# Relation layer of a four-layer graph network: two sweeps over the edges against one

## The chip, the cores and the metric

The kernel runs on one core of a Trainium2 chip. The metric is the device time of one launch in microseconds (us). The layer that is changed is the last of four; the other three and the preparation of the tables are as before, but for a few instructions named below.

## What is computed

The graph has 3125 nodes with 128 features and 53125 edges, sorted by destination `dst`. The relation layer (`_L3` in the reference) gives each edge one of four types r, and for each type

```python
h = (x @ W[r]).reshape(N, H, D)                       # H = 4 heads, D = 32
e_src = jnp.einsum('ehd,hd->eh', h[src], attn_src[r])
e_dst = jnp.einsum('ehd,hd->eh', h[dst], attn_dst[r])
e = leaky_relu(e_src + e_dst, negative_slope=0.2)
e_max = jnp.maximum(segment_max(where(mask, e, -1e30), dst), 0.0)
e_exp = where(mask, exp(e - e_max[dst]), 0.0)
e_sum = segment_sum(e_exp, dst)
out_rel = segment_sum(e_exp / (e_sum[dst] + 1e-8) * h[src], dst)
```

The sum of the four `out_rel`, a bias and x goes through a layer norm. The maximum per node, type and head has to be known before the first exponential of that node is taken.

## The kernel before

Edges lie in 416 tiles of 128, on the partitions; a step m takes G = 8 tiles, and there are M = 52 steps, each with four pairs of tiles (HALF = 4). A pair's nodes lie in a window of GW = 3 groups of GN = 8 nodes, V = 24 nodes. `relation_tables` (L2287) makes `h_table`, one row of ROW = 132 numbers for each node and type (128 of h and 4 of e_src), and `ed_table` with e_dst in three bf16 parts. Then the layer walks the 52 steps twice.

First sweep, `relation_scores` (L1687). POOL gathers a step's rows by eight indirect DMAs (`gather_rows`, L651) into one of two buffers; SP loads the indices, the nodes and types of the edges as rows (`rel_row`, `mixed`) and the four windows of `ed_table`, and writes the gathered rows to HBM again (`spill`, L1749). PE looks up the windows with 24 matmuls on a turned one-hot (L1824), each giving 17 columns for an edge: 4 types by 4 heads and a constant. DVE keeps the edge's own type (`relation_select`, L1673 and L1676), adds e_src (`total`, L1892), and makes `slope`, `gated`, `e` (L1894 to L1900) and its three parts (L1907 to L1913). For the maxima PE turns these tags (L1832, eight transposes), ACT copies them (L1806), and PE spreads them against the one-hots of node and type into PSUM (L1841, six matmuls of 512 columns): value minus a huge number for an edge that is not the node's. DVE reduces that in two instructions over 1536 elements each (`half_maxima`, L1919) and joins each result to `top` at an offset known only at run time (L1927); `load_groups` (L1680, the load itself in L1682) reads two such offsets from SBUF into registers of DVE ahead of every two joins. Then `top` is turned, split and stored as `top_table` (L1942 to L1951), and a new block begins with POOL clearing the accumulators.

Second sweep, `relation_edges` (L1954). SP reads the rows back from `spill` and windows of `top_table`; PE looks up (L2040) as before, DVE selects and takes the gap to the maximum (L2081, L2086), ACT makes `power` = exp(-gap), and POOL makes `placed` (L2013) and the messages `msg` = rows times `power` (L2007). DVE builds the one-hots `hot` (L2075) and `typed` (L2077, 768 elements), PE sums into PSUM with 16 matmuls for z (L2050) and 16 for the messages (L2055, f32, 96 columns), and DVE adds the four windows to `z` and `acc` in SBUF (L2095, L2098), at offsets from a `load_groups` of four values.

The order on an engine is the order in which `passes_loop` (L604) is given its stages, each with a lag in steps; its loop holds two steps, since buffers alternate. Between engines only semaphores order the work. An engine takes its instructions in order: a register load, a wait or a branch stands in the same queue as the arithmetic behind it.

## Time and profile before

| | |
|---|---|
| three runs of the kernel | 2719.59, 2720.02 and 2724.94 us, median 2720.02 |
| profiled execution | 2731.82 us |
| its span, first to last instruction | 2730.1 us |
| mean granted TensorE clock | 0.614 |
| busy in the span | PE 1908.9 (70%), DVE 1737.2 (64%), POOL 1480.0 (54%), ACT 968.0 (35%) |

The profiled execution lies 11.80 us above the median. The relation layer fills the time from about 1770 us to the end; its first sweep runs to about 2320 us, the second to about 2642 us, and the work on nodes ends the span. Busy shares over the whole span mix four layers with different limits, so the two sweeps are to be read by windows of their own.

### The profile page before, as it was taken

What the parts mean: (1) busy time and instruction counts of PE and PEld (TensorE: products, weight loads), DVE (VectorE), ACT (ScalarE), POOL (GpSimd) and SP (SyncE); (2) the same over time, 40 slices, a digit from 0 to 9 for tenths busy, and PEclk for the clock granted to TensorE, in tenths of its full rate; (3) what the DMA queues carried; (4) which work ended last, traced back from release to release, by engine and by line L of the source; (5) the groups of instructions that cost most, each with busy time, mean ns of one, the idle gap of its engine ahead of it and who ended that gap; (6) DMA issues with size and microseconds to landing.
All of it is one profiled execution on the core that took longest, in us unless ns stands there. A gap on an engine that the chain in (4) does not pass through costs nothing. (4 is left out here: it accounts for less than half of the span.)

```text
span 2730.1 us, 48707 instructions
## 1 busy us (share of the span) xinstructions
PE 1908.9 (70%) x12117; PEld 1345.8 (49%) x12117; DVE 1737.2 (64%) x4374; ACT 968.0 (35%) x1867; POOL 1480.0 (54%) x1442
## 2 busy tenths in 40 slices
PE   3899999987467676656599996444444444499973
PEld 1788878774345454434355654212222221499861
DVE  5777777775666666666743323356666666367668
ACT  2665655643633333332576674201011010111110
POOL 2777777755377777776301000177777775444442
PEclk9555565555755556665799998755555555555555
DMA  4343334325121121111756561544344343233310
GB/s 136 117 116 112 115 112 115 112 86 180 57 57 56 56 56 55 56 55 46 267 184 187 174 216 54 114 114 120 116 115 119 115 117 97 69 114 111 109 64 24
DMA packets 194259, 293.02 MB, mean 107 GB/s; under 512 B 83623, under 2 KB 133154, under 8 KB 193942
## 3 DMA queue, kind: packets, MB, share of 16 engines
q1 hardware_dynamic: 147606, 182.31, 21.4%
q0 software_dynamic: 46592, 109.98, 14.7%
q8 instruction: 28, 0.46, 0.1%
q14 instruction: 33, 0.27, 0.0%
HBM read 224.20 MB, written 67.93 MB: 107 GB/s over the span
## 5 line engine op out<-in xcount | busy, mean ns | idle before, releaser
L651 POOL DMA_INDIRECT rows<-row_table,idx x416 | 411.4, 989 | 170.5 <-issue 131.9
L651 POOL DMA_INDIRECT rows<-h_table,idx x416 | 401.6, 965 | 135.8 <-issue 130.4
L651 POOL DMA_INDIRECT kv<-kv_table,idx x416 | 398.9, 959 | 136.0 <-issue 135.6
L764 PE MATMUL ps_a<-key_hot,low_hot 128*128 128x396 bf16 (+1 forms) x832 | 327.2, 575 | 142.3 <-DVE grid L773 142.1
L1625 PE MATMUL ps<-t,counts 128*128 128x384 bf16 x1875 | 310.4, 330 | 25.9 <-DVE t L1638 19.6
L1602 ACT ACTIVATE counts<-raw,scale 128x2560 bf16<-128x2560 uint8 (+1 forms) x105 | 228.6, 2196 | 95.4 <-PE ps L1625 91.0
L764 PEld LDWEIGHTS ps_a<-key_hot,low_hot 128*128 128x128 bf16 x832 | 107.9, 141 | 308.1 <-DVE grid L773 160.3
L1625 PEld LDWEIGHTS ps<-t,counts 128*128 128x128 bf16 x1875 | 184.2, 98 | 152.6 <-ACT counts L1602 18.8
L750 ACT ACTIVATE apart<-iota_lo,lows 128x128 f32<-128x128 f32 x832 | 254.4, 388 | 3.4
L740 DVE TENSOR_SCALAR key_hot<-iota,keys 128x396 bf16<-128x396 int16 (+1 forms) x832 | 244.3, 364 | 12.9
L1806 ACT ACTIVATE tagged_t<-ps_b 12x1024 bf16<-12x1024 bf16 x52 | 52.7, 1014 | 516.7 <-PE ps_b L1832 516.7
L754 ACT ACTIVATE low_hot<-apart 128x1024 bf16<-128x1024 f32 x104 | 109.9, 1057 | 337.2 <-PE ps_a L764 335.1
L1841 PE MATMUL ps_m<-tagged_t,spread 76*128 76x512 bf16 x312 | 151.7, 625 | 103.6 <-ACT tagged_t L1806 66.1
L2055 PE MATMUL ps_s<-typed,msg 128*128 128x96 f32 x832 | 194.0, 428 | 13.7 <-POOL msg L2007 13.7
L942 PE MATMUL ps_q<-q_win,hot_t 36*128 36x128 f32 x832 | 176.9, 395 | 20.9 <-ACT hot_t L920 13.4
L2055 PEld LDWEIGHTS ps_s<-typed,msg 128*128 128x128 f32 x832 | 181.4, 331 | 18.9 <-POOL msg L2007 17.3
L1919 DVE TENSOR_REDUCE best<-ps_m 128x6 f32<-128x1536 f32 x104 | 181.7, 1747 | 0.1
L942 PEld LDWEIGHTS ps_q<-q_win,hot_t 36*128 36x128 f32 x832 | 161.7, 295 | 26.9 <-issue 18.7
L952 PEld LDWEIGHTS ps_s<-hot,msg 128*128 128x128 f32 x832 | 169.7, 301 | 9.2 <-issue 9.2
L1824 PE MATMUL ps_q<-win,hot_t 24*128 24x17 bf16 x1248 | 41.9, 172 | 187.4 <-DVE gated L1896 154.3
L1393 DVE TENSOR_TENSOR pre<-rows,ps_e 128x1024 f32<-128x1024 f32 x52 | 63.5, 1222 | 161.2 <-DMA rows<-row_table,idx 156.2
L1659 DVE TENSOR_REDUCE total<-ps 128x512 f32<-128x1536 f32 (+1 forms) x21 | 33.3, 1587 | 201.5 <-PE ps L1625 201.5
(355 smaller groups left out, 3224.7 us busy)
## 6 DMA issues: line engine op xcount, KB each, us to landing
raw<-a_bytes SPq DMA_DIRECT2D x90, 640.0 KB, 4.1
spill<-rows SPq DMA_DIRECT2D x52, 528.0 KB, 2.7
rows<-spill SPq DMA_DIRECT2D x52, 528.0 KB, 3.7
a_bytes<-grid SPq DMA_DIRECT2D x6, 1792.0 KB, 15.2
a_bytes<-grid SPq DMA_DIRECT2D x6, 1408.0 KB, 13.2
kv<-kv_table,idx POOLq DMA_INDIRECT x416
rows<-row_table,idx POOLq DMA_INDIRECT x416, 2.5
rows<-h_table,idx POOLq DMA_INDIRECT x416
```

What stands on the lines that cost most here:

```text
L651: pool.indirect_dma_start(rows[:, j, :], None, table, bass.IndirectOffsetOnAxis(idx[:, j:j + 1], 0)).then_inc(rows_in, 16)
L740: last = dve.tensor_scalar(a.key_hot[k][u][:, j, :], r.iota16[:, 0:a.width], a.keys[k][:, u * QE + j:u * QE + j + 1], None, ALU.is_equal)
L750: last = act.activation(a.apart[:, j * P:(j + 1) * P], r.iota_lo[:, :], ACT.Square, bias=a.lows[k][:, j:j + 1])
L754: act.activation(a.low_hot[k][:, :], a.apart[:, :], ACT.Relu, bias=1.0, scale=-1.0).then_inc(a.low_done, 1)
L764: last = pe.matmul(a.ps[u][:, 0:a.width], a.low_hot[k][:, (u * QE + j) * P:(u * QE + j + 1) * P], a.key_hot[k][u][:, j, :], start=j == 0, ...
L942: last = pe.matmul(ps_q[:, j * P:(j + 1) * P], hot_t[k][:, j * P:(j + 1) * P], q_win[k][:, j // QE, :], start=True, stop=True)
L952: pe.matmul(ps_s[k][:, u * QV:(u + 1) * QV], msg[k][:, j, :], hot[k][:, j, :], start=j % QE == 0, stop=j % QE == QE - 1)
L1602: act.activation(counts[i][:, :, 0:width * P], plane, ACT.Copy, scale=scale[:, :]).then_inc(cast_done, 1)
L1625: last = pe.matmul(to[:, j * CHUNK:j * CHUNK + PARTS * P], counts[i][:, s_, j * P:(j + 1) * P], t[apply % 2][:, i * RING + s_, :], start=i ...
L1841: last = pe.matmul(ps_m[half][:, g * CHUNK:(g + 1) * CHUNK], spread[:, g, :], tagged_t[k][:, half * CHUNK:(half + 1) * CHUNK], start=True, ...
L1919: dve.tensor_reduce(best[k][:, :, half * 2:half * 2 + 2], ps_m[half][:, :].rearrange("p (g u e) -> p g u e", g=GW, u=2), AX.X, ALU.max).th ...
L2055: last = pe.matmul(ps_s[k][:, u * R * V:(u + 1) * R * V], msg[k][:, j, :], typed[k][:, j, :], start=j % 2 == 0, stop=j % 2 == 1)
```

## The change

`relation_scores` and `relation_edges` become one function, `relation_sweep`, with one loop (`sweep_loop`). At a tick t DVE, PE and ACT work on five steps at once: look-up for t, scores and tags for t-1, maxima for t-2, the look-up of the maxima and exponentials for t-3, messages and sums for t-4. Since the edges are sorted, a node's maximum is complete two steps after its last edge; preparation now works out whether that holds (`late`), and asks for three rounds of the sweep in place of one where it doesn't. The loop holds four ticks for the ring of four row buffers (SLOTS); four ticks before it and four behind it are written out, 56 ticks in all.

- Rows stay in the ring until the messages are made. The spill, its reading back, `top_table`, the second load of `rel_row` and the second look-up of 24 matmuls by window are gone, and so are the steps between the sweeps.
- Look-ups are by type: a row of the window is a node and type, 96 partitions of 12 columns. `relation_select`, `gated` and the constant column go. `typed_row`, made in preparation, is broadcast to 96 partitions.
- The maximum of an edge's node is found by `find` on PE: 24 matmuls of `member`, the spread one-hot that ACT makes from PSUM (`members`, six Relu of 128x512), against `tall_parts`, which DVE makes from `top` (`make_tall`, eight small instructions).
- DVE reduces each spread matmul of 512 columns apart: six reductions a step.
- Messages and `placed` go from POOL to DVE; POOL has the gathers alone. The one-hot `typed` goes from DVE to ACT (`typed_hot`: eight Square of 128x144 and a Relu of 128x1152).
- Sums are by quad: two windows of 36 nodes for four tiles each, so 8 matmuls of 144 columns and 8 of 36, and two additions each to `z` and `acc`. ACT clears the accumulators.
- The offsets lie ready in tables; DVE loads four values for `top` at the head of a tick (`top_starts`), four again for `make_tall` (`tall_starts`), and two for the sums (`sum_starts`).

The diff's core (the stage list of each engine is at the end of its part):

```diff
+SLOTS = 4
+SPAN = 1 << 12
...
-            link(dve.tensor_scalar(count[:, 2:3], count[:, 1:2], 1.5, 1.0, ALU.is_gt, ALU.add))
+            macro = pair_rf[:, :, :].rearrange("p (m u) k -> p k m u", u=HALF)
+            dve.tensor_reduce(first[:, :], macro[:, 0, :, :], AX.X, ALU.min)
+            link(dve.tensor_reduce(last_group[:, :], macro[:, 1, :, :], AX.X, ALU.max))
+            dve.tensor_tensor(late[:, 0:M - 2], last_group[:, 0:M - 2], first[:, 2:M], ALU.is_ge)
...
+            link(dve.tensor_scalar(count[:, 2:3], again[:, :], 2.0, 1.0, ALU.mult, ALU.add))
...
+            with engine.Fori(head // SLOTS, M // SLOTS) as i:
+                for k in range(SLOTS):
+                    for lag, stage in stages:
+                        m = i * SLOTS + (k - lag)
+                        stage(m, (k - lag) % SLOTS, pairs + (i * (SLOTS // 2) + (k - lag) // 2), steps[lag] + m, q, c)
+            for t in range(M, M + reach):
+                tick(t)
...
+def relation_sweep(nc, d, r):
...
+            def load(m, s, pair, step, q, c):
...
-                groups = load_groups(nc, sp, mybir.EngineType.SP, r, m, 0, HALF)
+                sp.dma_start(typed_row[k][:, :], d["typed_row"][bass.ds(m * (G * P), G * P)].partition_broadcast(V * R)).then_inc(rel_in[k], 16)
+                bases = load_starts(nc, mybir.EngineType.SP, node_base, m, 0, HALF, NP - 1)
                 sp.wait_ge(look_done, free(step))
...
-                    sp.dma_start(win[k][:, u, :], d["ed_table"][bass.ds(base, V), :]).then_inc(win_in[k], 16)
+                    sp.dma_start(win[k][:, u, :], d["ed_table"][bass.ds(bases[u], V), :].rearrange("v (r c) -> (v r) c", r=R)).then_inc(win_in[k], 16)
...
-            def spill(m, k, pair, step, q):
-                sp.wait_ge(rows_in[k], rows_count(m, k))
-                sp.dma_start(d["spill"][bass.ds(m * P, P), :], rows[k][:, :, :].rearrange("p g f -> p (g f)")).then_inc(spill_out[k], 16)
...
+            def gather(m, s, pair, step, q, c):
...
-                pool.wait_ge(add_done, free(step))
-                pool.wait_ge(spill_done, free(step))
...
+                pool.wait_ge(msg_done, step + 1)
+                gather_rows(pool, rows[s], d["h_table"], idx[k], rows_in[s], ticket)
...
+            def members(m, s, pair, step, q, c):
+                act.wait_ge(find_done, free(step))
+                for i in range(UNITS):
+                    half, g = divmod(i, GW)
+                    act.wait_ge(best_done, step * UNITS + (i + 5))
+                    act.activation(member[s % 2][:, g, half * CHUNK:(half + 1) * CHUNK], ps_m[(s * UNITS + i) % 4][:, :], ACT.Relu,
+                                   bias=1.0, scale=10.0 / BIG).then_inc(member_done, 1)
...
+            def typed_hot(m, s, pair, step, q, c):
+                k = s % 2
...
+                act.activation(shift[k][:, :], typed_quad[:, bass.ds(m * G, G)], ACT.Copy, scale=-1.0).then_inc(shift_in, 1)
+                act.wait_ge(shift_in, done(step))
+                for j in range(G):
+                    last = act.activation(apart[:, j, :], typed_window, ACT.Square, bias=shift[k][:, j:j + 1])
+                last.then_inc(apart_done, 1)
...
+            def exps(m, s, pair, step, q, c):
+                k = s % 2
+                act.wait_ge(gap_done, step + (SLOTS + 1))
+                act.activation(fall[k][:, :, :], gap[k][:, :, :], ACT.Relu).then_inc(fall_done, 1)
...
+            sweep_loop(act, r, ((tag_copy_done, 2), (member_done, 4), (shift_in, 2), (apart_done, 2), (typed_done, 2), (fall_done, 2), (exp_done, 2)),
+                       [(2, members), (3, typed_hot), (1, copy_tags), (3, exps)],
...
+            def spread_first(m, s, pair, step, q, c):
                 pe.wait_ge(tag_copy_done, done(step))
                 pe.wait_ge(mis_done, done(step))
-                for half in range(2):
-                    pe.wait_ge(best_done, step * 2 + (half + 1))
+                spread_units(s, step, range(4))
+
+            def spread_last(m, s, pair, step, q, c):
+                spread_units(s, step, range(4, UNITS))
+
+            def find(m, s, pair, step, q, c):
+                k = s % 2
+                pe.wait_ge(tall_done, done(step))
...
+                pe.wait_ge(member_done, step * UNITS + (UNITS + 4))
+                ahead = min(2, M - 1 - m) if isinstance(m, int) else 2
+                pe.wait_ge(own_done, step + (ahead + 3))
+                for j in range(G):
...
                     for g in range(GW):
...
+                        last = pe.matmul(found[:, j, :], member[k][:, g, j * P:(j + 1) * P],
+                                         tall_parts[k][:, (j // 2) * GW + g, :, :].rearrange("p n h -> p (n h)"), start=g == 0, stop=g == GW - 1)
+                last.then_inc(find_done, 1)
...
+            def sums(m, s, pair, step, q, c):
...
+                for j in range(G):
+                    u = j // QE
+                    pe.matmul(ps_s[k][0:RH, (2 * R + u) * QV:(2 * R + u + 1) * QV], placed[k][:, j, :, :].rearrange("p r h -> p (r h)"),
+                              hot[k][:, j, :], start=j % QE == 0, stop=j % QE == QE - 1)
+                pe.wait_ge(msg_done, step + (SLOTS + 1))
...
+                for j in range(G):
+                    u = j // QE
+                    last = pe.matmul(ps_s[k][:, u * R * QV:(u + 1) * R * QV], msg[k][:, j, :], typed[k][:, j, :], start=j % QE == 0, stop=j % QE == QE - 1)
+                last.then_inc(seg_done, 1)
...
+            sweep_loop(pe, r, ((look_done, 2), (tag_turn_done, 2), (spread_done, 2 * UNITS), (find_done, 2), (seg_done, 2)),
+                       [(2, spread_first), (2, spread_last), (4, sums), (3, find), (0, look_up), (1, turn_tags)])
...
+            def scores(m, s, pair, step, q, c):
                 dve.wait_ge(look_done, done(step))
-                relation_select(dve, r, look[:, :, 0:RH], picked, m, step, mul_done, pick_done, tmp)
...
+                own = r.e[:, bass.ds(m * G, G), :]
+                dve.tensor_tensor(own, own, look[:, :, :], ALU.add).then_inc(own_done, 1)
+                dve.wait_ge(own_done, done(step))
+                dve.wait_ge(rows_in[s], slot_count(m, s))
+                dve.tensor_tensor(total[:, :, :], rows[s][:, :, P:ROW], own, ALU.add).then_inc(add_done, 1)
                 dve.wait_ge(add_done, done(step))
...
+                dve.wait_ge(gap_done, step + 1)
+                dve.scalar_tensor_tensor(score[s][:, :, :], total[:, :, :], 0.2, total[:, :, :], ALU.mult, ALU.max).then_inc(score_done, 1)
...
-            def half_maxima(m, k, step, q, half):
+            def half_maxima(m, s, step, half):
...
-                dve.wait_ge(spread_done, step * 2 + (half + 5))
-                dve.tensor_reduce(best[k][:, :, half * 2:half * 2 + 2], ps_m[half][:, :].rearrange("p (g u e) -> p g u e", g=GW, u=2),
...
-                groups = load_groups(nc, dve, mybir.EngineType.DVE, r, m, half * 2, 2)
...
+                for g in range(GW):
+                    i = half * GW + g
+                    dve.wait_ge(spread_done, step * UNITS + (i + 2 * UNITS + 1))
+                    dve.tensor_reduce(best[k][:, g, half * 2:half * 2 + 2], ps_m[(s * UNITS + i) % 4][:, :].rearrange("p (u e) -> p u e", u=2),
+                                      AX.X, ALU.max).then_inc(best_done, 1)
+                dve.wait_ge(best_done, step * UNITS + ((half + 1) * GW + 4))
...
+            def top_starts(m, s, pair, step, q, c):
+                starts_of[2] = load_starts(nc, mybir.EngineType.DVE, top_base, m, 0, HALF, GX - GW)
+
+            def tall_starts(m, s, pair, step, q, c):
+                starts_of[3] = load_starts(nc, mybir.EngineType.DVE, top_base, m, 0, HALF, GX - GW)
+
+            def sum_starts(m, s, pair, step, q, c):
+                starts_of[4] = nc.values_load_multi_w_load_instructions(quad_base[0:1, bass.ds(m * 2, 2)], engines=[mybir.EngineType.DVE], min_val=0, max_val=NP - 1)[1]
...
+            def make_tall(m, s, pair, step, q, c):
...
+                dve.wait_ge(part_done, step * HALF + (3 * HALF + later))
...
                 for u in range(HALF):
...
+                    last = dve.tensor_tensor(tall[:, u * GW:(u + 1) * GW, :], bc(top[:, bass.ds(starts_of[3][u], GW)], 2, [P, GW, H3]),
+                                             bc(own_head[:, :], 1, [P, GW, H3]), ALU.mult)
+                last.then_inc(tall_order, 1)
+                hi, mid, lo = (tall_parts[k][:, :, n, :] for n in range(PARTS))
+                dve.wait_ge(tall_order, step * 3 + 1)
+                dve.wait_ge(find_done, free(step))
+                dve.tensor_copy(hi, tall[:, :, :]).then_inc(tall_order, 1)
+                dve.wait_ge(tall_order, step * 3 + 2)
+                dve.tensor_tensor(mid, tall[:, :, :], hi, ALU.subtract)
+                dve.tensor_tensor(tall_rest[:, :, :], tall[:, :, :], hi, ALU.subtract).then_inc(tall_order, 1)
+                dve.wait_ge(tall_order, step * 3 + 3)
+                dve.tensor_tensor(lo, tall_rest[:, :, :], mid, ALU.subtract).then_inc(tall_done, 1)
...
+            def gaps(m, s, pair, step, q, c):
+                k = s % 2
+                dve.wait_ge(find_done, done(step))
+                if not isinstance(m, int) or m + 3 < M:
+                    dve.wait_ge(look_done, step + 6)
+                dve.tensor_reduce(peak[:, :, :], found.rearrange("p g (n h) -> p g h n", h=H3), AX.X, ALU.add).then_inc(peak_done, 1)
+                dve.wait_ge(peak_done, done(step))
+                known = r.peak[:, bass.ds(m * G, G), :]
+                dve.tensor_tensor(known, known, peak[:, :, :], ALU.max).then_inc(known_done, 1)
+                dve.wait_ge(known_done, done(step))
+                dve.wait_ge(fall_done, free(step))
+                dve.tensor_tensor(gap[k][:, :, :], known, score[s][:, :, :], ALU.subtract).then_inc(gap_done, 1)
...
+            def make_hot(m, s, pair, step, q, c):
+                dve.wait_ge(seg_done, free(step))
+                rel = r.quad_rel[:, bass.ds(m * G, G)]
+                dve.tensor_tensor(hot[s % 2][:, :, :], bc(window, 1, [P, G, QV]), bc(rel, 2, [P, G, QV]), ALU.is_equal).then_inc(hot_done, 1)
...
+            def messages(m, s, pair, step, q, c):
+                k = s % 2
+                dve.wait_ge(exp_done, done(step))
+                dve.wait_ge(seg_done, free(step))
+                dve.tensor_tensor(placed[k][:, :, :, :], bc(r.type_hot[:, bass.ds(m * G, G), :], 3, [P, G, R, H3]),
                                   bc(power[k][:, :, :], 2, [P, G, R, H3]), ALU.mult).then_inc(place_done, 1)
...
+                dve.tensor_tensor(msg[k][:, :, :].rearrange("p g (h c) -> p g h c", h=H3),
+                                  rows[s][:, :, 0:P].rearrange("p g (h c) -> p g h c", h=H3),
+                                  power[k][:, :, :].unsqueeze(3).to_broadcast([P, G, H3, P // H3]), ALU.mult).then_inc(msg_done, 1)
...
+            sweep_loop(dve, r, [(semaphore, 2) for semaphore in two] + [(msg_done, SLOTS), (gap_done, SLOTS)],
+                       [(2, top_starts), (2, first_maxima), (4, messages), (0, turned_hot), (3, tall_starts), (2, last_maxima), (3, make_tall), (1, scores), (4, sum_starts),
+                        (1, split), (1, mismatch), (3, make_hot), (3, gaps), (4, accumulate)], next_pass, next_cycle)
```

The order of DVE's instructions shows where the register loads lie. Before, in the first sweep (two joins of maxima, with ISA and REGISTER_ALU the sequencer's own instructions):

```order
L1927 TENSOR_TENSOR top_9493<-top_9493,best_9493 128x3
L1918 REGISTER_ALU
L1919 TENSOR_REDUCE best_9493<-ps_m_9493 128x3x2
L1682 ISA
L1682 TENSOR_LOAD pair_group
L1682 ISA x4
L1923 REGISTER_ALU
L1925 REGISTER_ALU
L1927 ISA
L1927 TENSOR_TENSOR top_9493<-top_9493,best_9493 128x3
L1925 REGISTER_ALU
```

The load of two values stands behind a reduction of 1536 elements. Before, in the second sweep, the load of four values stands behind the one-hot `typed`:

```order
L2075 TENSOR_TENSOR hot_11420<-ps_w,group_rel 128x192
L2077 TENSOR_TENSOR typed_11420<-ps_w,typed_rel 128x768
L1682 TENSOR_LOAD pair_group
L1682 ISA x8
L2090 REGISTER_ALU
L2094 ISA
L2095 ISA
L2095 TENSOR_TENSOR z<-z,ps_s_11420 16x24
```

In the changed kernel DVE's tick begins like this, behind the last addition of the tick ahead:

```order
L2162 TENSOR_TENSOR z<-z,ps_s_9506 16x36
L2164 REGISTER_ALU
L2165 REGISTER_ALU
L2165 TENSOR_TENSOR acc_9505<-acc_9505,ps_s_9506 128x4x36
L1688 ISA
L1688 TENSOR_LOAD top_base
L1688 ISA x8
L2079 ISA
L2082 ISA
L2083 TENSOR_REDUCE best_9506<-ps_m_9506 128x2
```

What stands ahead of the load now is the addition to `acc` of 144 elements. The second load of four values stands behind the messages and the turned one-hot:

```order
L2150 TENSOR_TENSOR msg_9506<-rows_9506,power_9506 128x1024
L2041 ISA
L2042 ISA
L2043 TENSOR_SCALAR hot_t_9506<-typed_row_9506,look_rung 96x1024
L1688 ISA
L1688 TENSOR_LOAD top_base
L1688 ISA x8
L2082 REGISTER_ALU
L2083 TENSOR_REDUCE best_9506<-ps_m_9506 128x2
```

It is new, and stands ahead of the second half of the reductions. The load of two values for the sums stands between `score` and its parts:

```order
L2059 REGISTER_ALU
L2060 SCALAR_TENSOR_TENSOR score_9506<-total 128x32
L2099 ISA
L2099 TENSOR_LOAD quad_base
L2099 ISA x4
L2068 TENSOR_SCALAR tagged_9506<-score_9506 128x8x4
L2069 ISA
L2070 TENSOR_TENSOR rest<-score_9506,tagged_9506 128x32
```

There it follows an instruction of 32 elements that waits for `total`.

## Rows read from the trace of the kernel before

**Rows 1.** windows of the two sweeps: busy PE, PEld, DVE, ACT, POOL, PEclk
```profile
1771.00:2320.00 549.00, 249.21 (x1976) 110.47 (x1976) 365.05 (x939) 52.73 (x52) 401.58 (x416) 0.50 0.39 114
2350.00:2640.00 290.00, 269.80 (x2912) 254.10 (x2912) 195.04 (x668) 36.88 (x154) 118.60 (x104) 0.50 0.35 108
```

**Rows 2.** the gathers of rows, source line L651
```profile
L651 POOL DMA_INDIRECT rows<-h_table,idx x416: 951/955/1164, 1771.1 to 2303.6; - x139
```

**Rows 3.** timeline of one step of the second sweep, all engines
```profile
2500.74 3.73 PE L2055 MATMUL ps_s<-typed,msg 128*128 128x96 f32 x16
...
2503.37 0.95 DVE L2077 TENSOR_TENSOR typed<-ps_w,typed_rel 128x768 f32<-128x768 f32 x1
...
2504.40 0.81 PE L2040 MATMUL ps_q<-win,hot_t 24*128 24x17 bf16 x24
...
2505.28 0.17 DVE L2095 TENSOR_TENSOR z<-z,ps_s 16x24 f32 x1 [0.96 <-PE ps_s L2055]
2505.48 0.25 DVE L2098 TENSOR_TENSOR acc<-acc,ps_s 128x96 f32 x1
```

**Rows 4.** timeline of one step of the first sweep, DVE
```profile
2015.54 0.47 DVE L1881 TENSOR_SCALAR hot_t<-rel_row,look_rung 24x1024 bf16<-24x1024 int16 x1 [0.55 <-issue]
...
2018.49 0.19 DVE L1896 TENSOR_TENSOR gated<-slope,ps_q 128x32 f32<-128x32 f32 x1
2018.88 0.19 DVE L1900 TENSOR_TENSOR e<-e,gated 128x32 f32 x1 [0.21 <-DVE gated L1896]
...
2020.56 1.74 DVE L1919 TENSOR_REDUCE best<-ps_m 128x6 f32<-128x1536 f32 x1
2022.62 0.39 DVE L1927 TENSOR_TENSOR top<-top,best 128x3 f32 x2 [0.32 <-DVE best L1919]
```

**Rows 5.** DVE's sequencer (DVEq), load of four values, second sweep, from 2502
```profile
L1682 DVEq FUSED_REGOPS  x5: 75/183/211, 2503.1 to 2504.5; - x5
...
L1682 DVEq SEQ_ASSERT  x4: 23/23/33, 2503.9 to 2504.7; - x4
...
L1682 DVEq TENSOR_LOAD <-pair_group x1: 355/355/355, 2503.2 to 2503.2; - x1
```

**Rows 6.** the same, load of two values, first sweep, from 2012
```profile
L1682 DVEq FUSED_REGOPS  x3: 77/183/192, 2012.6 to 2013.6; - x3
...
L1682 DVEq TENSOR_LOAD <-pair_group x1: 524/524/524, 2012.7 to 2012.7; - x1
```

**Rows 7.** groups of DVE instructions by line and shape
```profile
L883 DVE TENSOR_TENSOR msg<-kv,const 128x1024 f32<-128x1024 f32 x52 | 63.5, 1221 | 17.3 <-ACT const L929 17.3
...
L867 DVE TENSOR_TENSOR hot<-const,rel 128x288 f32<-128x288 f32 x52 | 23.4, 451 | 0.0
...
L2086 DVE TENSOR_REDUCE gap<-terms 128x32 f32<-128x160 f32 x52 | 16.6, 320 | 4.1
...
L1676 DVE TENSOR_REDUCE picked<-tmp 128x32 f32<-128x128 f32 x52 | 14.9, 286 | 1.8
...
L1673 DVE TENSOR_TENSOR tmp<-ps_q,type_hot 128x128 f32<-128x128 f32 x52 | 14.1, 271 | 0.1
```

**Rows 8.** groups of PE and ACT instructions by line and shape
```profile
L750 ACT ACTIVATE apart<-iota_lo,lows 128x128 f32<-128x128 f32 x832 | 254.4, 388 | 3.4
...
L1841 PE MATMUL ps_m<-tagged_t,spread 76*128 76x512 bf16 x312 | 151.7, 625 | 103.6 <-ACT tagged_t L1806 66.1 <-DVE best L1919 37.5
...
L1832 PE MATMUL ps_b<-ident,tagged 128*76 128x128 bf16 x416 | 55.6, 315 | 33.6 <-DVE tagged L1913 33.6
...
L1806 ACT ACTIVATE tagged_t<-ps_b 12x1024 bf16<-12x1024 bf16 x52 | 52.7, 1014 | 516.7 <-PE ps_b L1832 516.7
...
L2311 ACT ACTIVATE out<-ps 128x512 f32<-128x512 f32 x25 | 14.9, 597 | 23.2 <-PE ps_a L2305 23.2
```

**Rows 9.** DVE timeline: first total and last acc of the layer
```profile
1782.73 0.19 DVE L1892 TENSOR_TENSOR total<-rows,picked 128x32 f32<-128x32 f32 x1 [4.70 <-DMA rows<-h_table,idx]
...
2641.49 0.26 DVE L2098 TENSOR_TENSOR acc<-acc,ps_s 128x96 f32 x1
```

More of the change, by code:

```diff
@@ L217, in _ @@
             dve.memset(r.eps[:, :], EPS)
+            dve.memset(r.nothing[:, :], 0)
             link(dve.memset(zero[:, :], 0.0))
@@ new lines, in sweep_loop, with tick @@
+def sweep_loop(engine, r, credits, stages, each_pass=None, each_cycle=None, start_cycle=None):
+    count = engine.value_load(r.passes[0:1, 0:1], min_val=1, max_val=PASS_MAX)
+    rounds = engine.value_load(r.passes[0:1, 2:3], min_val=1, max_val=3)
+    lags = sorted({lag for lag, _ in stages})
+    nothing = {lag: engine.value_load(r.nothing[0:1, lag:lag + 1], min_val=0, max_val=1) for lag in lags}
+    for semaphore, n in credits:
+        engine.sem_inc(semaphore, n)
+    reach = max(lag for lag, _ in stages)
+    head = -(-reach // SLOTS) * SLOTS
+    with engine.Fori(0, rounds) as c:
+        if start_cycle is not None:
+            start_cycle(c)
+        before = engine.snap(c * count)
+        with engine.Fori(0, count) as q:
+            n = engine.snap(before + q)
+            pairs = engine.snap(n * (M // 2))
+            steps = {lag: engine.snap(n * M + nothing[lag]) for lag in lags}
+            def tick(t):
+                for lag, stage in stages:
+                    m = t - lag
+                    if 0 <= m < M:
+                        stage(m, m % SLOTS, pairs + m // 2, steps[lag] + m, q, c)
+            for t in range(head):
+                tick(t)
+            with engine.Fori(head // SLOTS, M // SLOTS) as i:
+                for k in range(SLOTS):
+                    for lag, stage in stages:
+                        m = i * SLOTS + (k - lag)
+                        stage(m, (k - lag) % SLOTS, pairs + (i * (SLOTS // 2) + (k - lag) // 2), steps[lag] + m, q, c)
+            for t in range(M, M + reach):
+                tick(t)
+            if each_pass is not None:
+                each_pass(n, q)
+        if each_cycle is not None:
+            each_cycle(c)
@@ L1690, in relation_scores @@
+def relation_sweep(nc, d, r):
     with Memory(nc) as mem:
         idx = mem.two("idx", [P, G], I32)
-        type_f, typed = mem.sb("type_f", [P, T]), mem.sem("typed")
-        rows = mem.two("rows", [P, G, ROW])
-        rel_row = mem.two("rel_row", [V, G * P], I16)
+        typed_set = mem.sem("typed_set")
+        rows = [mem.sb(f"rows{n}", [P, G, ROW]) for n in range(SLOTS)]
+        typed_row = mem.two("typed_row", [V * R, G * P], I16)
         mixed = mem.two("mixed", [MIX, G * P], I16)
-        hot_t = mem.two("hot_t", [V, G * P], BF16)
@@ L1697, in relation_scores @@
-        win = mem.two("win", [V, HALF, PARTS * LC], BF16)
-        tmp = mem.sb("tmp", [P, G, H3, R])
-        picked, total, slope, gated, rest = (mem.sb(n, [P, G, H3]) for n in ("picked", "total", "slope", "gated", "rest"))
+        hot_t = mem.two("hot_t", [V * R, G * P], BF16)
+        win = mem.two("win", [V * R, HALF, PARTS * H3], BF16)
+        total, rest = mem.sb("total", [P, G, H3]), mem.sb("rest", [P, G, H3])
+        score = [mem.sb(f"score{n}", [P, G, H3]) for n in range(SLOTS)]
         tagged = mem.two("tagged", [P, G, TAG], BF16)
@@ L1807, in _ @@
[L1807 to L1811 removed]
+                act.wait_ge(spread_done, step * UNITS + UNITS)
+                act.activation(tagged_t[s % 2][TAG0:TAG, :], ps_b[TAG0:TAG, :], ACT.Copy).then_inc(tag_copy_done, 1)
```

505 lines of the change are left out of this document (217 added, 288 removed).

## The prediction

> **What bounds the kernel now.** I first cut the relation layer out of the span by windows. In the 549 us of the first sweep POOL is busy 401.58 us, DVE 365.05 and PE 249.21 [rows 1]. None is full, yet the 416 gathers start from 1771.1 to 2303.6 us, one every 1.283 us [rows 2]: the first sweep goes by POOL's gathers, about 10.27 us a step, while DVE works 365.05 / 52 = 7.02 us a step and waits for rows. In the second sweep PE is busy 269.80 of 290 us, and DVE 195.04, or 3.75 us a step [rows 1]; the 16 matmuls of the messages alone take 3.73 us, and DVE waits for them at `z` [rows 3]. A step there costs 5.5 us, by PE. The granted clock is 0.50 in both, the level of 1.2 GHz, also where PE is busy 93% of the time, so I forecast no gain from a better clock.
>
> So two sweeps with different limits cost 10.27 + 5.5 = 15.8 us a step. From the first `total` to the last `acc` the layer takes 1782.73 to 2641.75, 859.0 us, or 16.5 us a step with the passage between the sweeps [rows 9]. The change lays the two over one another. POOL's 10.27 us then hide everything that takes less, and the question is what DVE needs in one tick, for it gets the work of both sweeps and the messages of POOL.
>
> **DVE's tick, its arithmetic.** Before: 7.02 + 3.75 = 10.77 us. Removed: selection .27 + .29 and the second selection with its reduction .27 + .32 [rows 7], `gated` .19 [rows 4], `typed` .95 [rows 3], one of two turned one-hots .47 [rows 4]; sums by quad are two pairs of additions for four: 4 x (.17 + .25) [rows 3] less 2 x (.18 + .30) is .72. Together 3.5. (.30 is 144 elements by the line through 160 elements at .320 and 1024 at 1.221 [rows 7], 1.042 ns an element and .153 us fixed.) Added: messages 1.22 and `placed` .27 by the same shapes [rows 7]; six reductions of 512 elements at .69 by that line are 4.14 for two of 1.74 [rows 4], so .66; `make_tall`, eight instructions of 12 to 48 elements, .17 to .20 each, 1.5; the three instructions behind `find` .25 + .19 + .19; one-hot of 288 for 192 elements, .45 [rows 7] against .35 by the line, .10. Together 4.4. Sum 11.7 us of arithmetic.
>
> Between instructions: one with a wait of its own starts .03 to .04 behind its predecessor where the sequencer is ahead (`acc` at 2505.48 behind `z`, 2505.28 + .17 [rows 3]), and .21 behind where it isn't (`e` behind `gated` [rows 4]). I count 16 such hand-overs at .04, two joins to `top` at .32 [rows 4], three starts at .21: 1.9 us. A loop branch is a fourth of .55 [rows 4], as the loop now holds four ticks: .15. So DVE needs 13.6 to 13.8 us without its register loads.
>
> **The register loads.** A load of four values occupies DVE's sequencer from 2503.1 to 2504.7: the TENSOR_LOAD .355, then .183 and .023 for each value, 1.65 us in all [rows 5]. One of two values takes .524 and its three FUSED_REGOPS, about 1.2 us [rows 6]. Nothing behind it is issued meanwhile. Before, each stood behind a long instruction: the one of four behind `typed` (.95), those of two behind a reduction of 1.74 us, after which `top` is only .32 late [rows 3, 4]. In the changed order two have no such cover:
> - `top_starts`, behind an addition of .30: it begins as that is issued. 1.65, plus the waits behind it, less what is left of the addition: 1.7 us exposed.
> - `tall_starts`, behind messages and turned one-hot: the latter is issued while messages (1.22) run, so 1.22 + .47 - 1.65 would cover it all if issued at once; the waits between let it begin about 1 us into them. I take .45 exposed.
> - `sum_starts`, behind `score`, which is issued only when `total` is done: 1.24 less the .19 of `score`, with the wait behind it, 1.2 us exposed.
>
> Sum 3.35, and a tick of P = 13.8 + 3.35, with .15 for waits of one engine on another, **17.3 us**.
>
> One rule speaks otherwise here. The Trainium skill, in "Runtime: NRT & Kernel Launch", section "Instruction fetch mechanics", has a TENSOR_LOAD at "~200 ns/register even for bulk"; by that alone four values would be .8 us and two .4, and P about 15.1. The trace agrees on the part for each value (.183 + .023 [rows 5]) and adds .35 to .55 ahead of it, and the time of the rows counts in my sum.
>
> **The other engines in that tick.** ACT: six Relu at .597 (3.6), eight Square at about .31 in a train (254.4 / 832 [rows 8]), so 2.5, a Relu over 1152 elements 1.2, the copy 1.01, four small ones 1.0: 9.3 us. POOL: gathers 10.27, the messages gone. PE: spreads 6 x .49 (151.7 / 312 [rows 8]), sums, eight of 144 columns and eight of 36 in place of 32 of 96 and 24: by columns 3.73 x 1152/1536 + .6 = 3.4 to 4.0, look-up .81 [rows 3], transposes 8 x .134 = 1.07 [rows 8], find .8 to 3.2, together 9 to 12. For `find` the bounds are the look-up with as many matmuls and 17 columns, .81 us [rows 3], and 24 transposes of 128 columns, 3.2; with 12 columns the first is near, and I take .9. All lie under 17.3. The chain over engines from the last part of the tags: turn 1.07, copy 1.01, spread .63 and hand-overs .45 is 3.15 us [rows 8]; tags are done at about 12.9 in the tick, so the next tick's first reduction could start at 16.1, under the load. It is hidden, but by 1.2 us only. SP's traffic falls: spill and reload go, `typed_row` for 96 partitions (192 KB) comes. All of it costs nothing while a tick is 17 us against 10.27 of gathers.
>
> **The sum.** Setting up costs 3 us more before the first `total` (1785.7). The first three steps go by gathers, to 1816.5. Then 48 ticks of 17.3 are 830.4: 2646.9. The four ticks written out at the end shrink as stages run out: 7 us are left of the tick then running, and 13, 8.8 and 7.1 us for the rest, 36 in all by the parts above: 2682.9. Steps at the end of the pass 2.7: 2685.6 against 2641.75, +43.9. Preparation has nine short dependent instructions more, +2.5 us. Together +46.5. Against the profiled execution, 2731.8 + 46.5 = 2778.3; it lay 11.8 above the median of the runs, so by the median **2766 us**. Break-even is at P = 17.3 - 46.5/48 = 16.33 us: one microsecond of a tick in seventeen. About 0.2% (5.4 us) is what a measurement of this kernel can tell from no change, .11 us of a tick.
>
> **Rivals.**
> - *The loads are hidden* (faster, .22). If DVE's sequencer runs further ahead than I read, or only the part of each value counts (4 x .206 [rows 5], so .8 us exposed at the first load, none at the second and .35 at the third: 1.15 in place of 3.35), P is 15.1 and the median 2659; if nothing is exposed, the chain of PE and ACT takes over: tags at 11.25, plus 3.15 is 14.4, and the median 2627. The rule of the Trainium skill's page "Runtime: NRT & Kernel Launch" would come out as the first of these. For the rival: z came only .58 after its load's end at 2504.7 though other code stands between [rows 3, 5], so part of what I charge is code that the change drops. Against: the idle before `top` and `hot_t` [rows 4] shows that the sequencer does hold DVE up. It decides below P = 16.33: it needs 1 of the 3.35 us. With partial hiding the time is 2680 to 2715.
> - *find is a long wait* (slower still, .13). At 3.2 us, PE goes from the last `own` at 10.2 through find and look-up to 14.3, `gaps` starts .8 to .9 late, P is 18.1 and the median 2804. For it: f32 values in three bf16 parts make new weights for every matmul. Against: the look-up's 24 weight loads fit in .81.
> - *Each small sequencer instruction costs more in the longer tick* (.10): 37 arithmetic instructions each with waits; at .05 more each P is 19, the median 2848.
> - *The change runs three rounds, not one* (.01): a node's window open over more than two steps. 53125 edges on 3125 nodes are 17 a node, and a step of 1024 holds some 60 nodes, so none should span three steps; it would add two sweeps of 48 x 17.3 + 50, some 880 us each.
>
> **How the numbers follow.** My forecast, P from 16.5 to 18.0 us (2728 to 2800), has .49; its own middle is 2766. The rival of hidden loads has .22, and .05 lies between, within 0.2% of no change; find .13, slow sequencer .10, three rounds .01. The range leaves out the fully hidden loads (2627, 2659; about .12) below, and the last two's tails above: 2680 to 2850. Faster .22, same .05, slower .73.
>
> **What would show it.** In the changed profile: gathers with slack and POOL idle between steps; no spill; DVE idle of 1.7 us before the first reduction of a tick (L2083), .4 before the fourth, 1.2 before the first part of the tags (L2068), with no other engine as the cause; PE at clock 0.50; 48 ticks of 17.3 us. Wrong would be: those idles under half, a tick under 16.3, or DVE waiting at L2083 for PE, or ahead of `gaps` for `find`, by more than a few tenths. If DVE's arithmetic per tick is not 11.7 us within .6, the sum of the first part is at fault, not the loads.

## The result, and the profile after

Five runs of the changed kernel take 2733.81 to 2742.95 us, median 2736.99, against 2722.9 for five of the kernel before: ratio 1.0058, 95% interval 1.0039 to 1.0076. It is slower, by 14 us and not by the 46 forecast; the measured time is inside the stated range, but the loss that I put a number on was three times too large. The profiled execution takes 2742.95 us (11.1 more than the profiled one of before), its span 2741.0.

The windows view of the 48 ticks of the loop (start and end, length, busy us of PE, PEld, DVE, ACT, POOL, granted clock, DMA share, GB/s) and the gathers:

```profile
1812.00:2618.00 806.00, 499.51 (x4511) 353.29 (x4507) 535.98 (x1776) 425.20 (x912) 371.50 (x381) 0.59 0.21 48
```
```profile
L667 POOL DMA_INDIRECT kv<-kv_table,idx x416: 942/947/1110, 66.8 to 592.2; - x139
L667 POOL DMA_INDIRECT rows<-row_table,idx x416: 940/945/1984, 737.2 to 1268.3; - x139
L667 POOL DMA_INDIRECT rows<-h_table,idx x416: 938/945/1425, 1762.6 to 2607.2; - x139
```

Against [rows 1] POOL is no longer the busiest engine, and no other engine is near full: DVE, the busiest, works 536 of 806 us. A loop of four ticks takes 67.4 us, 16.9 a tick, and the gathers of the relation layer spread over 845 us against 533 [rows 2]. The reader should ask what DVE does with the other third. Its timeline over one inner tick, from the last addition of the tick ahead to the first reduction of the next:

```profile
2238.08 0.30 DVE L2165 TENSOR_TENSOR acc<-acc,ps_s 128x144 f32 x1
...
2239.90 1.89 DVE L2083 TENSOR_REDUCE best<-ps_m 128x2 f32<-128x512 f32 x3 [1.52 <-PE ps_m L1960]
2242.01 0.46 DVE L2089 TENSOR_TENSOR top<-top,best 128x3 f32 x2 [0.23 <-DVE best L2083]
...
2244.66 1.88 DVE L2083 TENSOR_REDUCE best<-ps_m 128x2 f32<-128x512 f32 x3 [0.23 <-issue]
...
2250.80 0.18 DVE L2068 TENSOR_SCALAR tagged<-score 128x32 bf16<-128x32 f32 x1 [1.15 <-issue]
...
2255.81 1.88 DVE L2083 TENSOR_REDUCE best<-ps_m 128x2 f32<-128x512 f32 x3 [1.52 <-PE ps_m L1960]
```

From reduction to reduction that is 15.91 us. The three idles of 1.52, .23 and 1.15 us stand where the three register loads are. The first is put down to PE's spread matmul. The rows of DVE's sequencer, which issues its instructions (DVEq), tell otherwise (shortest/median/longest ns, first and last start):

```profile
L1688 DVEq FUSED_REGOPS  x5: 64/183/190, 2238.1 to 2239.4; - x5
...
L1688 DVEq SEQ_ASSERT  x4: 23/23/23, 2238.8 to 2239.6; - x4
...
L1688 DVEq TENSOR_LOAD <-top_base x1: 345/345/345, 2238.2 to 2238.2; - x1
```
```profile
2238.32 1.88 PE L1960 MATMUL ps_m<-tagged_t,spread 76*128 76x512 bf16 x4 [1.27 <-ACT tagged_t L1894]
```

The four spreads run from 2238.32 in 1.88 us, so the first is there at about 2238.8. The load ends at 2239.6, and .3 us of the sequencer's own steps behind it the reduction starts. The wait on PE is the one that the profile names, but it had long been satisfied.

What the forecast had far too low is at the head of each fourth tick, behind the loop's branch:

```profile
2207.25 1.88 DVE L2083 TENSOR_REDUCE best<-ps_m 128x2 f32<-128x512 f32 x3 [4.41 <-issue]
```
```profile
L1720 DVEq COMPARE_BRANCH  x1: 63/63/63, 2202.6 to 2202.6; - x1
...
L1720 DVEq FUSED_REGOPS  x1: 104/104/104, 2205.4 to 2205.4; - x1
```

Between the loop's branch and the first instruction behind it lie 2.7 us in which DVE's sequencer shows nothing; then comes the load. The tick with the branch takes 18.9 us from reduction to reduction (2255.81 to 2274.68). From `total` to `total` the four ticks of a loop take 16.5, 15.8, 16.1 and 19.1 us, so the one with the branch is 3.0 us longer than the mean of the others. In the profile's table of queues (packets, MB, share of 16 engines) the code that is fetched has grown from 33 packets on q14 and 28 on q8 to

```profile
q14 instruction: 93, 0.76, 0.1%
q8 instruction: 31, 0.51, 0.1%
```

The packets of q14 come at the branches too: one begins 1.0 to 1.3 us behind each of the eleven branches that are taken (the twelfth leaves the loop, and .04 us follow it). In the window from this branch to the next instruction, 2202.6 to 2205.4:

```profile
q14 instruction: 1, 0.01, 0.8%
```

In the first sweep of the kernel before, the same view from 1850 to 2290 us has no instruction packet at all. DVE's loop body has 458 instructions, counted with its ISA rows and without ten rows of semaphores. The two bodies before had 111 and 92; their branch has .24 us behind it, and stands in an idle of .55 us [rows 4].

### The profile page after: what moved, and what is told of

It is laid out like the page before. It is cut to its first block and busy times, and to the rows that moved or that the text cites. A ratio compares the mean times of both kernels' runs of the same rounds, so it can differ in the third digit from the quotient of the medians.

```text
span 2741.0 us, 48615 instructions
## 1 busy us (share of the span) xinstructions
PE 1895.8 (69%) x12113; PEld 1327.9 (48%) x12113; DVE 1755.4 (64%) x4707; ACT 1352.8 (49%) x2645; POOL 1337.1 (49%) x1337
## 3 DMA queue, kind: packets, MB, share of 16 engines
q1 hardware_dynamic: 142667, 130.38, 16.1%
## 5 line engine op out<-in xcount | busy, mean ns | idle before, releaser
L667 POOL DMA_INDIRECT rows<-row_table,idx x416 | 400.3, 962 | 170.7 <-issue 131.5
L1901 ACT ACTIVATE member<-ps_m 128x512 bf16<-128x512 f32 x312 | 186.2, 597 | 292.4 <-DVE best L2083 292.3
L2083 DVE TENSOR_REDUCE best<-ps_m 128x2 f32<-128x512 f32 x312 | 196.1, 684 | 132.2 <-PE ps_m L1960 69.5
L1960 PE MATMUL ps_m<-tagged_t,spread 76*128 76x512 bf16 x312 | 160.7, 620 | 159.6 <-ACT member L1901 93.2
L1996 PE MATMUL ps_s<-typed,msg 128*128 128x144 f32 x832 | 199.2, 426 | 0.0
L958 PE MATMUL ps_q<-q_win,hot_t 36*128 36x128 f32 x832 | 162.5, 371 | 19.4 <-ACT hot_t L936 13.1
L1960 PEld LDWEIGHTS ps_m<-tagged_t,spread 76*128 76x128 bf16 x312 | 37.3, 120 | 268.5 <-ACT member L1901 166.1
L1378 PEld LDWEIGHTS ps_s<-hot,msg 128*128 128x128 f32 x832 | 152.3, 272 | 17.4 <-issue 13.7
L958 PEld LDWEIGHTS ps_q<-q_win,hot_t 36*128 36x128 f32 x832 | 147.4, 271 | 24.7 <-issue 19.1
```

What stands on the lines that cost most here:

```text
L667: pool.indirect_dma_start(rows[:, j, :], None, table, bass.IndirectOffsetOnAxis(idx[:, j:j + 1], 0)).then_inc(rows_in, 16)
L958: last = pe.matmul(ps_q[:, j * P:(j + 1) * P], hot_t[k][:, j * P:(j + 1) * P], q_win[k][:, j // QE, :], start=True, stop=True)
L1378: last = pe.matmul(ps_s[k][:, u * QV:(u + 1) * QV], msg[k][:, j, :], hot[k][:, j, :], start=j % QE == 0, stop=j % QE == QE - 1)
L1901: act.activation(member[s % 2][:, g, half * CHUNK:(half + 1) * CHUNK], ps_m[(s * UNITS + i) % 4][:, :], ACT.Relu, bias=1.0, scale=10.0 / B ...
L1960: pe.matmul(ps_m[(s * UNITS + i) % 4][:, :], spread[:, g, :], tagged_t[s % 2][:, half * CHUNK:(half + 1) * CHUNK], start=True, stop=True). ...
L1996: last = pe.matmul(ps_s[k][:, u * R * QV:(u + 1) * R * QV], msg[k][:, j, :], typed[k][:, j, :], start=j % QE == 0, stop=j % QE == QE - 1)
```

## The experiments

Each was timed against the kernel before on its own chip; I compare ratios, and .1% is 2.7 us. The changed kernel's ratio is 1.0058.

**late_top** changes one place of DVE's order; `half_maxima` is split into reductions and joins for it.

```diff
-                       [(2, top_starts), (2, first_maxima), (4, messages), ...
+                       [(2, first_maxima), (2, top_starts), (2, first_tops), (4, messages), ...
```

> The load of four values for the joins to top (top_starts) is moved from the head of DVE's tick to behind the third reduction. Theory A (the load itself holds back the first reduction, though the trace names a spread matmul of PE as releaser: the load's last sequencer instruction lies at 2239.6, the reduction starts at 2239.90, the spread matmul had begun at 2238.32): an inner tick goes from 15.9 to about 15.3 us, and the first tick behind the loop's branch loses about 1.5 us more; 36 x .6 + 12 x 1.5 is 40 us, 2697 us. Theory B (PE's spread releases the reduction, as the row of waits says): no gain, and up to .3 us a tick lost at the joins, 2735 to 2750 us.

Measured: 2707.69 us, ratio .9955 (.9940 to .9970), 28 us less than the change, where theory A had 40. PE as releaser (theory B) would have given nothing; it falls. The ticks:

```profile
2235.64 1.89 DVE L2083 TENSOR_REDUCE best<-ps_m 128x2 f32<-128x512 f32 x3 [0.58 <-PE ps_m L1960]
2238.38 0.47 DVE L2092 TENSOR_TENSOR top<-top,best 128x3 f32 x2 [0.86 <-DVE best L2083]
...
2253.68 1.89 DVE L2083 TENSOR_REDUCE best<-ps_m 128x2 f32<-128x512 f32 x3 [2.97 <-issue]
```

The idle ahead of the reduction is .58 us now, and here PE really is what it waits for; but .63 of it comes back at the joins, where the load isn't fully covered by one reduction of .69. From `total` to `total` four ticks take 64.8 us for 67.4: 1.4 less in the tick with the branch, .8 in the one behind it and .4 in the other two together, not the .6 in each that I expected.

**sum_hidden** moves the load of two values from behind `score` to behind the sixth reduction.

```diff
-                       ... (2, last_maxima), (3, make_tall), (1, scores), (4, sum_starts),
+                       ... (2, last_maxima), (4, sum_starts), (2, last_tops), (3, make_tall), (1, scores),
```

> The load of two values for the sums is moved from behind score to behind the sixth reduction. Theory A (a register load costs what it holds the sequencer for, less the instruction it hides under): the idle of 1.14 us ahead of the tags goes, at most .3 comes back at the joins, 48 x (.9 to 1.1), so 2684 to 2694 us. Rival: the tick is held by something that does not start from the tags (PE or ACT); then DVE only waits 1.1 us longer elsewhere, 2732 to 2740 us.

Measured: 2687.98 us, ratio .9882 (.9866 to .9899), 48 us less than the change: 1.0 us a tick, of the idle of 1.15. The joins pay nothing for it, and the tags follow `score` at once:

```profile
2235.17 0.46 DVE L2092 TENSOR_TENSOR top<-top,best 128x3 f32 x2 [0.22 <-DVE best L2083]
...
2237.87 0.19 DVE L2060 SCALAR_TENSOR_TENSOR score<-total 128x32 f32<-128x32 f32 x1
2238.10 0.18 DVE L2068 TENSOR_SCALAR tagged<-score 128x32 bf16<-128x32 f32 x1
```

**body12** lengthens the loop.

```diff
-            with engine.Fori(head // SLOTS, M // SLOTS) as i:
-                for k in range(SLOTS):
+            body = 12 if head else SLOTS
+            with engine.Fori(0, (M - head) // body) as i:
+                for k in range(head, head + body):
...
```

> The loop on PE, ACT and DVE holds twelve ticks and runs four times, in place of four ticks and twelve times. Theory A (the 4.4 us of idle on DVE once in four ticks are a taken branch of a body of 458 instructions, whose first instruction comes 2.7 us behind it): eight of twelve such idles shrink to the 1.5 to 1.9 us of the other ticks, 8 x 3.2 is 26 us less, 2711 us. Rival (it comes with the ring of four buffers, each fourth tick): still twelve idles of 4.4 us, 2737 us. A third case: code three times as long is fetched late in sequence, slower than 2740 us.

Measured: 2716.39 us, ratio .9983 (.9969 to .9996), 20 us less than the change, where I expected 26: eight taken branches fewer, 2.5 us each. In its trace only every twelfth tick is long (19.2 to 19.4 us from `total` to `total`, the others 15.7 to 16.6), so the long tick belongs to the branch and not to the ring of four. Behind each branch that is left DVE pauses as it did, and now PE and ACT pause too:

```profile
L1721 PEldq COMPARE_BRANCH  x1: 3526/3526/3526, 2178.4 to 2178.4; - x1
...
L1721 DVEq COMPARE_BRANCH  x1: 73/73/73, 2180.6 to 2180.6; - x1
...
L1721 ACTq COMPARE_BRANCH  x1: 58/58/58, 2180.8 to 2180.8; - x1
...
L1721 DVEq FUSED_REGOPS  x1: 104/104/104, 2183.4 to 2183.4; - x1
L1721 ACTq FUSED_REGOPS  x1: 133/133/133, 2183.6 to 2183.6; - x1
```

In the loop of four ticks, where PE's body has some 460 instructions and ACT's some 140, PE's branch itself took .22 us (COMPARE_BRANCH) and ACT went on .2 us behind its own. With twelve ticks, some 1380 and 410 instructions, PE's branch takes 3.5 to 4.0 us and ACT pauses for 2.5 to 2.8. What these new pauses cost no run isolates.

**all12, all4 and all24** have both loads moved, with loop bodies of 12, 4 and 24 ticks.

> All three at once. Theory A: the sum of the three less what they share, about 36 + 50 + 15, so 2625 to 2645 us; a tick of 14.2 to 14.6 us, by DVE's 13.0 us of arithmetic with short idles or by the chain turn, copy, spread behind the tags. Theory B: only the gain of the load for the sums and of the branch, 2660 to 2690 us.

> Both loads moved, with the loop of four ticks as in the changed kernel. In the version with twelve ticks the first tick of a loop body takes 16.7 us against 14.4 for the others, for the 2.7 us between DVE's branch and the next instruction. Theory A (each taken branch of this long body costs that once): eight branches more at 2.3 us, 2629 + 18 = 2647 us. Rival (the body's length does not matter, other causes shaped the 12-tick result): 2629 us.

> Both loads moved, loop of 24 ticks, run twice. Theory A: two branches fewer than with twelve ticks, 4 to 5 us less, 2624 us. Rival (straight code is fetched too slowly and its length costs): over 2632 us.

Measured: 2629.21 us (.9671, .9652 to .9690), 2653.63 (.9721, .9705 to .9738) and 2628.95 (.9637, .9621 to .9653). all12 is 105 us below the change, and the three single gains sum to 96, which is the same within their intervals: they add up. Against all12, four ticks a body cost .50% or 14 us where I expected 18, and 24 ticks save .34% or 9 where I expected 5; the medians of all12 and all24 read alike only because the chips differ. In the three traces the ticks with a taken branch are the only ones of the 48 over 16 us (16.5 to 16.8), the rest 14.0 to 14.8.

**pool_msg12** is all12 with one part of the change undone: `messages`, with `placed`, moves from DVE back to POOL, ahead of the gathers.

```diff
-            sweep_loop(pool, r, (), [(0, gather)], reset)
+            sweep_loop(pool, r, ((msg_done, SLOTS), (place_done, 2)), [(4, messages), (0, gather)], reset)
```

> The version with both loads moved and twelve ticks in the loop (2629 us), and in addition messages and placed back on POOL, ahead of its gathers. On DVE 1.5 us of arithmetic go: a tick of 14.3 us becomes 12.8 if DVE is what bounds it, and POOL then has 10.3 of gathers and 2.3 of messages, 12.6, nearly as much: 48 x 1.5 is 72 us less, 2557 us; with POOL and DVE waiting for one another in turn 13.3 us a tick, 2580 us. Rival (the chain over PE and ACT bounds the tick at 14.3): no gain, 2625 to 2635 us.

Measured: 2620.19 us, ratio .9623 (.9601 to .9645): 13 us less than all12 by the ratios, where 1.5 us of DVE's work in each tick would be 72. Neither case of mine was right, and the trace shows where it went:

```profile
2188.03 1.91 POOL L1891 TENSOR_TENSOR msg<-rows,power 128x1024 f32<-128x1024 f32 x1
...
2190.93 0.48 DVE L2054 TENSOR_SCALAR hot_t<-typed_row,look_rung 96x1024 bf16<-96x1024 int16 x1
...
2192.53 1.89 DVE L2094 TENSOR_REDUCE best<-ps_m 128x2 f32<-128x512 f32 x3 [1.12 <-issue]
```

The messages on DVE, 1.22 us long, had been the cover of `tall_starts`, the second load of four. Without them it lies bare for 1.12 us.

**pool_loads12** is pool_msg12 with that load behind the sixth reduction and the load for the sums behind the one-hot `hot`.

```diff
-  ... (0, turned_hot), (3, tall_starts), (2, last_maxima), (4, sum_starts), (2, last_tops), ... (3, make_hot), (3, gaps)
+  ... (0, turned_hot), (2, last_maxima), (3, tall_starts), (2, last_tops), ... (3, make_hot), (4, sum_starts), (3, gaps)
```

> Messages on POOL, twelve ticks; the load for make_tall moves from behind the turned one-hot, where it stands without the cover of the messages and costs 1.12 us of idle, to behind the sixth reduction, and the load of two for the sums to behind the one-hot hot. Theory A (the 1.5 us of arithmetic saved were given back to that load): the 1.12 us go, up to .6 comes back at the joins and .2 at the peak: 48 x .3 to .8, 2582 to 2606 us. Rival (POOL's gathers and messages, 12.6 us, and the chain over PE and ACT hold the tick at 14.3): 2616 to 2624 us.

Measured: 2567.51 us, ratio .9411 (.9395 to .9426), 58 us below pool_msg12, more than the 14 to 38 expected: in the tick shown .65 us of idle are left of the load for the sums (.7 in most ticks), and those of the joins are .41 and .23. It is the fastest kernel here, 161 us below the kernel before:

```profile
2182.01 0.26 DVE L2151 TENSOR_REDUCE peak<-ps_q 128x32 f32<-128x96 f32 x1 [0.65 <-issue]
...
2186.10 0.47 DVE L2103 TENSOR_TENSOR top<-top,best 128x3 f32 x2 [0.41 <-DVE best L2094]
...
2189.16 0.47 DVE L2103 TENSOR_TENSOR top<-top,best 128x3 f32 x2 [0.23 <-DVE best L2094]
```

**The layers ahead.** In the profiles the block of `relation_scores` began at 1757.33 us, that of `relation_sweep` at 1742.61, though the layers before have the same code. Four runs ask why.

> The kernel before, unchanged, profiled once more. In the five profiles of changed kernels one gather instruction of the two first layers, whose code is the same, takes 940/946 ns (shortest, median) against 951/956 in the one profile of the kernel before, and the gathers of row_table end at 1265 to 1272 us against 1284. If that is the change's doing, this profile shows 951/956 and about 1284 again; if it is chance of one execution, it can show 940/946 and 1270.

> The changed kernel with the tensor spill declared in HBM, at its old place, and never used. Theory C (tables lie elsewhere in HBM without it, which shortens the gathers of the unchanged layers): gathers at 951/956 again, layers ahead of the relation layer some 10 us longer, 2745 to 2750 us. Rival (a shift of the tiles in SBUF, or the program of POOL itself): 940/946, 2730 to 2740 us.

> The kernel before with the changed kernel's small tile of 8 integers on one partition declared, which shifts all tiles behind it in SBUF. If the shift makes the difference of the gathers: 940/946 and 2706 to 2712 us. If not: 951/956 and 2717 to 2724 us.

> The kernel before with the change's part of the preparation alone: typed_row is made and stored, and the chain that looks for late maxima is worked out (here its result asks for one more round if it is set, which these data do not). Theory: nine short instructions and a store cost 2 to 3 us, 2725 us, and the gathers stay at 951/956 ns. Rival (the extra store, one more transfer of SP, is what makes the gathers of the first layers shorter): 940/946 ns, and 2714 to 2718 us.

Measured: before_again 2719.13 us in one run; after_spill 2739.22 (1.0056, 1.0038 to 1.0073), as the change; before_tile 2723.06 (1.0006, .9995 to 1.0017); before_prep 2723.8 (.9981, .9971 to .9990), not the 2.5 us more that I expected of the added preparation. The preparation itself is longer in its trace, as the first gather starts at 67.7 us for 64.8 in before_again; where the time comes back the runs don't show. The gathers of the kernel before, profiled once more:

```profile
L651 POOL DMA_INDIRECT kv<-kv_table,idx x416: 952/957/1137, 64.8 to 595.0; - x139
L651 POOL DMA_INDIRECT rows<-row_table,idx x416: 951/955/2002, 738.5 to 1274.7; - x139
```

The second line ended at 1284.2 in the first profile, and those of the relation layer began at 1760.9 us in place of 1771.1, so some 10 us of the difference was one execution's chance. But the duration is no chance: 951/955 or 951/956 in all four profiles of a kernel with two sweeps, 940/944 or 940/945 in each of the ten with one, where those gathers end at 1264 to 1272 us. An unused spill tensor, the shift of a tile and the added preparation are not the cause. What is stays open.

## Why the prediction was wrong in size

The place was right: DVE, with its register loads laid bare. The sign was right by luck. Break-even was put at a tick of 16.33 us; the mean tick is 16.8, but the ticks without a branch take 16.1, and with the forecast .15 for the branch that is 16.3, at break-even or just below it. The change is slower than the kernel before only by what its branches cost over their forecast. Two steps of the sum carry most of the miss: the layers ahead, put at +2.5 us, and the tick, where the branch was put far too low and the other terms together about 1 us too high. In us of the profiled executions (before, 859.0 from the first `total` to the last `acc`):

| step of the prediction | forecast | measured |
|---|---|---|
| layers ahead of the relation layer | +2.5 | -14.7 |
| block start to the first `total` (25.4 before) | 28.4 | 31.8 |
| first to fourth step after | 30.8 | 37.5 |
| 48 ticks | 830.4 | 806.1 |
| rest, to the last `acc` | 36 | 30.9 |
| steps behind it | +2.7 | +3.8 |
| together against before | +46.5 | +11.1 |

- **The layers ahead**, for which the prediction had only the preparation's +2.5 us, missed 17 us. 10 of them were in the execution that I took for the kernel before, and I had placed it 11.8 above the median without asking in which layer; against before_again the block begins 4.5 us earlier and not 14.7, and the whole is +23.6. In the profiled executions the end of the issue of the `ed_table` store is followed by the next block after 8.0 us in place of 11.4, which I had not priced and no run explains. The gathers of the first two layers, also unexplained, are the other difference seen.
- **DVE's arithmetic.** Forecast 11.7 us, 11.2 busy in the tick of 15.9. Within the bound that I gave.
- **Register loads exposed**: forecast 1.7, .45 and 1.2, measured 1.52, .23 (.04 to .4 by the tick) and 1.15, so 2.9 for 3.35. late_top and sum_hidden confirm the first and the third as cause, 28 and 48 us. The second load is covered nearly whole.
- **Hand-overs between DVE's instructions**: 1.9 forecast, 1.8 are left when arithmetic and loads are taken from the 15.9, so the rival of a slow sequencer falls; so does that of three rounds, as there are 52 `total` in the trace.
- **Head and tail.** I had the first three steps go by gathers, 10.27 us each; they took 10.3, 13.0 and 14.2, while DVE gets the work of one more stage with each. The tail was 5 us shorter than its parts.
- **Waits of one engine on another**: .15 forecast, none in the inner tick; the chain by turn, copy and spread stayed hidden, and `find` took .76 us, at the lower bound, so that rival falls.
- **The loop's branch.** ".15 a tick" was a fourth of the .55 that the old loop shows. I took a row from a body of about 100 instructions for one of 458. Measured: the tick with the branch is 3.0 us over the mean of the other three, .75 a tick, and body12 gives 2.5 us for a branch taken away, .6 a tick. The term was put at a fourth or a fifth of its size. The eleven branches taken cost 28 us by body12 and 33 by the trace, more than the 14 that the change loses: with eight of them gone, and nothing else altered in the code, body12 is at .9983. Its size also hid that the other terms together, 17.15 us, were 1.0 above the 16.1 of the ticks without a branch, and 1.25 above the 15.9 of the tick shown.
- **The clock**: I expected a granted clock of 0.50; the mean over the 48 ticks is 0.59, and 0.61 in the tick shown. As nothing waits for PE in that tick it can't have given much, but no run isolates it.

The Trainium skill, "Runtime: NRT & Kernel Launch", section "Instruction fetch mechanics", says that a taken branch whose target lies outside the instruction pages at hand must fetch it before execution goes on. The trace agrees as far as it shows: 2.7 us between branch and next instruction, with a packet of code begun in each such pause, and 60 more packets on q14 in all. The price of a register in the same section of the Trainium skill stood in the prediction as a rival, and that one the trace corrects: 183 + 23 ns a value agree with its 200, but a load of four values adds about 345 ns ahead of them and one of two about 530.

The rival of hidden loads was the wrong reading for the kernel as it is, and the right one for what could be made of it: all4 has the loads under long instructions and nothing else changed, and is at .9721. The order of the change did not put them there.

## What to carry to other kernels

An engine that is 66% busy can still set the pace: look at its sequencer's own rows before the releaser that the profile names, since a wait can be the last and not the longest thing ahead of an instruction. A register load held DVE's sequencer for 1.65 us with four values and about 1.2 us with two. It belongs behind the issue of a long instruction on the same engine, with nothing that waits between; moving that long instruction to another engine takes its cover away. When a loop body grows several times over, measure the cost of its branch anew, on every engine that runs the loop: here fewer and longer rounds paid, though PE and ACT began to pause as well.

## What the runs showed of the hardware

- DVE's branch to the head of a body of 458 or some 1370 instructions is followed by 2.7 to 3.1 us without an instruction (3.3 to 3.5 in pool_loads12), against some .25 us in a body of 111. Among the long bodies of 4, 12 and 24 ticks the pause doesn't grow with the length.
- The length at which the pause sets in differs by engine: PE's branch took .22 us with some 460 instructions and 3.3 to 4.0 with some 1380; ACT paused for .2 us with some 140 and for 2.4 to 2.9 with 410 or more. Where between these lengths it sets in no run shows.
- The chip ran some 1370 or 2740 instructions of straight code on DVE without a visible stall: 24 ticks a body were faster than 12.
- In the changed kernel DVE's TENSOR_LOAD took 527 to 541 ns for the load of two values and 339 to 364 for the loads of four. No run shows why the shorter list took longer.
- POOL's gather instruction is 1.2% shorter in every kernel with one sweep, in layers whose code is the same. No cause was found; an unused tensor in HBM, a tile of 32 bytes and the added preparation are excluded, and POOL's own program, which differs in the relation layer, was not tested.
